# Gated attention and expert layers on one core: other tables of counts for joining the two lanes on each engine

## The chip, the cores and the metric

One core of one Trainium2 chip runs the whole program. The metric is the device time of one execution in microseconds; lower is better. The time before is the median of three executions.

## The reference

Four layers follow one another on an input x of 8 sequences, 256 positions and 128 features. Each layer is an attention sublayer and a feed-forward sublayer, each added to x through a tanh gate after a layer norm:

```python
x = x + tanh(g_xattn[a]) * attention_a(layernorm(x), ctx, ...)
x = x + tanh(g_ffn[a]) * ffn_a(layernorm(x), ...)
```

The attentions of layers 0, 1 and 2 have 16 heads of 8 features; layer 0 applies ReLU to its projections, layer 1 adds an adjacency table and masks by sequence, layer 2 has one shared mask. The attention of layer 3 has a single head of 64 features whose result is tiled sixteen times before the output product. The feed-forwards are: layer 0, eight experts with SELU and a SELU gate network, the two best experts weighted; layer 1, two quantised linear maps with GELU; layer 2, eight experts with SiLU and low-rank additions, the two best; layer 3, sixteen small experts with GELU on slices of 16 features, the two best.

## The kernel before, in words

The eight sequences are worked on two at a time: four turns (i = 0 to 3) of 512 positions. A job is one sublayer of one turn. The 16 attention jobs and the 16 feed-forward jobs each stand in one list, ordered by layer and then by turn (`jobs_of`, L52). Each engine (TensorE, ScalarE, VectorE, GpSimd, SyncE) has two lanes: `a`, all attention jobs one after another, and `f`, all feed-forward jobs one after another. A lane is a Python generator that issues a few instructions and then yields, and `play` (L63) joins the two into the one instruction stream of the engine: it reads a table of words, where `a5` means five steps of lane a and `f3` three steps of lane f, and at the end runs both lanes out. The tables stand, written out, in `ORDER` (L121 to L167), one string for each engine. So the order inside a lane is fixed, and the tables decide only how the lanes are interleaved on each engine. Engines run their streams in order and meet through semaphores, which each step waits for where it needs a result of another engine; the tables change none of these waits.

The order of the jobs ties the lanes: the feed-forward of turn i in layer a needs the attention of the same turn and layer, and the attention of the next layer needs that feed-forward. The attention lane uses PSUM banks 0 to 4, the feed-forward lane banks 5 to 7.

The places that the steps below touch:

- An attention of layers 0 to 2 on TensorE begins with the query and value products (L632, L634), the next job's keys (L615), and then waits for the stacked q and k, which are cut into bf16 parts and moved by DMA, before its score products (L650 bias, L655 scores for the maxima, L679 and L684 scores for the exponentials, L707 values). On ScalarE the exponentials are L1138.
- The class attention of layer 3 is short. TensorE: k, v, q (L776, L778, L783), scores (L790), transposes of the weights (L797), head (L805), output product (L811), transposes of the normalised x (L593). VectorE: copy of v (L1491), maxima (L1495), L1500 and L1502 to scale, copies (L1507), L1510, and the sum into x with the next norm (L1347, L1340, L1321, L1324, L1326, L1334). ScalarE: copies L1153, L1156, L1165, four exponentials L1160, and the copy of the transposes L1070. The square root of the norm is one GpSimd instruction (L393).
- The feed-forward of layer 0: input slices L864, output quarters L845.
- The feed-forward of layer 2 (silu experts): gate logits (L936), then 16 steps of two products (L964, L966), a SiLU on ScalarE (L1235), a product on VectorE (L1698); every second step also has the output product of an expert (L953) and its weighted sum (L1555). At the end come transposes of the gates (L976), the bias product (L981), the sums into x (L1712, L1340), the norm and its transposes (L593).
- The feed-forward of layer 3 (head experts): one product (L994), its bf16 parts on VectorE (L1722 to L1725) which DMAs stack (L522), the logits (L998), the gates on VectorE (L1729 to L1760) which go through DRAM (L527, L506), and 16 gelu steps: four products L1012, four GELUs L1259 through two PSUM banks in turn, one output product L1026 in four parts, one VectorE product L1773 with the gates and one GpSimd addition L548. It ends with the output product L1048.

Functions of ScalarE lie in tables: an exponential after a GELU or a SiLU, or the reverse, has a table load ahead of it, put there when the program is built.

## Time and profile before

| | us |
|---|---|
| median of 3 executions | 1733.57 (1733.03 to 1737.12) |
| the profiled execution's own time | 1737.35 |
| its span, first to last instruction | 1735.5 |
| TensorE matmuls busy | 1286.3 (74%) |
| VectorE busy | 971.0 (56%) |
| ScalarE busy | 788.9 (45%) |
| GpSimd busy | 391.0 (23%) |
| mean granted TensorE clock | 0.830 |

The span is the time between the first and the last instruction of the profiled execution. Times in the rows below are microseconds from the start of the span. PE is TensorE's matmuls, PEld its weight loads, DVE VectorE, ACT ScalarE and POOL GpSimd. A float32 matmul counts as two instructions. What stands in brackets is the idle time of the engine just before the instruction and what ended it. The granted clock is 1.00 at 2.4 GHz and 0.50 at 1.2 GHz.

### The profile page before, as it was taken

The numbers are of one execution on the slowest core, as the hardware profiler recorded it, in microseconds if no ns is written. First come the engines' busy times: TensorE is split into PE (matmuls) and PEld (weight loads), VectorE is DVE, ScalarE is ACT, GpSimd is POOL, SyncE is SP. The second block draws the span as 40 slices with busy tenths as digits, with TensorE's granted clock in tenths as the row PEclk, the third lists the DMA queues.
The fourth block names the chain that finished last, engine by engine and source line by source line (L and its number), as shares of the span: only waits on it lengthen the run. The fifth ranks groups of instructions, "written<-read, shape, count | busy, mean of one in ns | idle before, by whom it ended". The sixth has DMA issues, their size and how long they took to land. (4 is left out here: it accounts for less than half of the span.)

```text
span 1735.5 us, 21148 instructions
## 1 busy us (share of the span) xinstructions
PE 1286.3 (74%) x7708; PEld 644.0 (37%) x7708; DVE 971.0 (56%) x2496; ACT 788.9 (45%) x1128; POOL 391.0 (23%) x456
## 2 busy tenths in 40 slices
PE   2567897979877696647656797897988868575756
PEld 2324464644554362222312344344445531111111
DVE  2346657565787877859673645535544562424242
ACT  0044654727546371523533174372564336373645
POOL 4505020211114043340202002010000025252524
PEclk9768898988989797758568898897999968685959
DMA  8403131231313121020110102001000012222121
GB/s 259 97 9 72 44 79 32 68 67 30 81 50 66 35 66 19 14 48 2 19 19 20 19 2 36 2 19 19 2 1 1 1 30 92 56 72 67 61 73 61
DMA packets 49222, 78.57 MB, mean 45 GB/s; under 512 B 15056, under 2 KB 34272, under 8 KB 48496
## 3 DMA queue, kind: packets, MB, share of 16 engines
q0 software_dynamic: 18752, 34.69, 8.1%
q1 hardware_dynamic: 25616, 25.25, 7.0%
q10 hardware_dynamic: 4752, 17.30, 3.5%
q8 instruction: 61, 1.00, 0.2%
q14 instruction: 41, 0.34, 0.1%
HBM read 52.63 MB, written 2.10 MB: 32 GB/s over the span
## 5 line engine op out<-in xcount | busy, mean ns | idle before, releaser
L1409 DVE TENSOR_REDUCE nm<-ps 128x4 f32<-128x1024 f32 x160 | 190.5, 1220 | 88.0 <-PE ps L655 86.8
L1259 ACT ACTIVATE hT<-ps,w_l_b 128x512 f32<-128x512 f32 x256 | 158.0, 684 | 89.8 <-PE ps L1012 87.1
L455 POOL DMA_DIRECT2D kS<-kp x144 | 81.2, 571 | 452.0 <-PE ps L684 450.0
L845 PEld LDWEIGHTS ps<-l_ring,hT 128*128 128x128 f32 x1152 | 152.8, 204 | 58.6 <-issue 56.6
L845 PE MATMUL ps<-l_ring,hT 128*128 128x128 f32 x1152 | 159.1, 291 | 10.3 <-DVE acc L1555 6.1
L1012 PE MATMUL ps<-ex,w1s 96*128 96x512 bf16 x256 | 106.3, 459 | 76.9 <-ACT hT L1259 40.1
L864 PE MATMUL ps<-xT,l_ring 128*128 128x512 f32 x288 | 156.8, 646 | 2.9 <-DMA l_ring<-in_l_wio 1.2
L1187 ACT ACTIVATE ex<-ps,l_exp_bias 128x512 f32<-128x512 f32 x144 | 99.0, 688 | 116.1 <-PE ps L864 113.7
L1631 DVE SCALAR_TENSOR_TENSOR hT<-ex,rl 128x512 f32<-128x512 f32 x144 | 100.1, 708 | 92.5 <-ACT rl L1188 64.8
L1138 ACT ACTIVATE pT<-ps 128x1024 f32<-128x1024 f32 x128 | 128.2, 1023 | 44.0 <-PE ps L684 43.1
L393 POOL TENSOR_TENSOR rstd<-vare,mhalf 128x4 f32<-128x4 f32 x40 | 43.2, 1081 | 464.9 <-DVE vare L1326 391.0
L1773 DVE SCALAR_TENSOR_TENSOR rl<-ps,w_l_b,l_ring 128x512 f32<-128x512 f32 x64 | 48.0, 750 | 167.1 <-PE ps L1026 145.3
L655 PE MATMUL ps<-kS,qS 48*128 48x256 bf16 x768 | 87.6, 323 | 72.5 <-issue 26.2
L707 PE MATMUL ps<-pT,vA 128*32 128x256 f32 x1536 | 115.9, 429 | 21.1 <-ACT oT L1114 17.6
L1235 ACT ACTIVATE ex<-ps,w_l_bias 128x512 f32<-128x512 f32 x64 | 44.0, 687 | 145.6 <-PE ps L964 145.3
L1188 ACT ACTIVATE rl<-ps,w_l_bi 128x512 f32<-128x512 f32 x144 | 98.7, 686 | 0.0
L1012 PEld LDWEIGHTS ps<-ex,w1s 96*128 96x128 bf16 x256 | 20.5, 100 | 201.6 <-ACT hT L1259 137.9
L1555 DVE SCALAR_TENSOR_TENSOR acc<-ps,gw,acc 128x128 f32<-128x128 f32 x224 | 62.8, 342 | 56.1 <-PE ps L953 45.9
L1026 PE MATMUL ps<-hT,w_l_w 128*32 128x512 f32 x512 | 81.2, 711 | 17.2 <-DVE rl L1773 14.6
L1698 DVE SCALAR_TENSOR_TENSOR hT<-ps,w_l_bias,ex 128x512 f32<-128x512 f32 x64 | 47.9, 749 | 80.1 <-ACT ex L1235 47.0
L1138 ACT ACTIVATE pT<-pT 128x1024 f32<-128x1024 f32 x64 | 67.0, 1055 | 53.4 <-DVE pT L1434 52.6
L684 PE MATMUL ps<-qS,kS 50*128 50x256 bf16 x768 | 80.2, 300 | 12.7 <-DVE pT L1434 6.3
(259 smaller groups left out, 2169.0 us busy)
## 6 DMA issues: line engine op xcount, KB each, us to landing
l_ring<-in_l_wio ACTq DMA_DIRECT2D x33, 512.0 KB, 3.6
l_ring<-f_gate_rows POOLq DMA_DIRECT2D x64, 256.0 KB, 3.6
kS<-kp POOLq DMA_DIRECT2D x144, 64.0 KB, 3.6
qS<-qp SPq DMA_DIRECT2D x144, 64.0 KB
w_l_w<-in_l_w SPq DMA_DIRECT2D x3, 1024.0 KB
ex<-l_ring POOLq DMA_DIRECT2D x24, 128.0 KB, 4.6
pT<-in_l_wo SPq DMA_DIRECT2D x1, 2048.0 KB
m<-in_mask_q POOLq DMA_DIRECT2D x4, 512.0 KB, 4.5
```

What stands on the lines that cost most here:

```text
L455: pool.dma_start(kS[row:row + DH, :, :], kp[64 * g:64 * g + 64, part, :])\
L655: last = pe.matmul(bank(sl + g)[:, qt * S:(qt + 1) * S], qS[row:row + KS, j, at:at + P], kS[row:row + KS, j, b * S:(b + 1) * S], start=not ...
L707: last = pe.matmul(ps[32 * g:32 * g + VW, 4, w % 2 * S:(w % 2 + 1) * S], vA[:, 2 * b + kt, 2 * HP * jj + g, :], pT[:, (2 * w + g // HP) % ...
L845: last = pe.matmul(bank(7)[:, t * P:(t + 1) * P], hT[:, e % 2, fc, t * P:(t + 1) * P], wo[:, fc * P:(fc + 1) * P], start=fc == 0, stop=fc ...
L864: pe.matmul(bank(5 + n % 2), ring[:, k % RING, 0, fc * P:(fc + 1) * P], xT[i][:], start=True, stop=True).then_inc(sem("f0_in"), 1)
L1012: pe.matmul(bank(5 + n % 2), w1s[:, ep * P:(ep + 1) * P], st3[0:KS3, 4 * a + h, :], start=True, stop=True).then_inc(sem("f3_in"), 1)
L1138: act.activation(pT[:, v % NPB, :], scores, ACT.Exp).then_inc(sem("p_ready"), 1)
L1187: act.activation(ex[:, n % 4, :], bank(5 + n % 2), ACT.Exp, bias=l0_exp_bias[:, n:n + 1])
L1188: act.activation(rl[:, n % 4, :], bank(5 + n % 2), ACT.Relu, bias=W["l0_bi"][:, n:n + 1])\
L1259: act.activation(hid3[:, n % 8, :], bank(5 + n % 2), ACT.Gelu, bias=W["l3_b1"][:, ep:ep + 1])\
L1409: ins = dve.tensor_reduce(nm[:, 2 * b:2 * b + 2, :, j].rearrange("p t g -> p g t"), ps[:, sl:sl + 2, :].rearrange("p g (t k) -> p g t k", ...
L1631: dve.scalar_tensor_tensor(hT[:, e % 2, fc, :], ex[:, n % 4, :], ALPHA, rl[:, n % 4, :], ALU.min, ALU.add).then_inc(sem("f0_h"), 1)
```

## The change

Only the strings of `ORDER` for TensorE, ScalarE, VectorE and GpSimd are replaced. SyncE's stays. In the old tables a planner gave the attention lane's steps precedence where both lanes could go on; in the new ones the step with the longest chain of work behind it goes first. The lanes' instructions, their order within a lane, their waits, the buffers and the DMAs are the same; each engine issues the same number of instructions.

```diff
--- before.py
+++ after.py
@@ -120,46 +120,47 @@
 
 ORDER = {
     "PE": (
-        "a108 f6 a5 f4 a3 f5 a f16 a6 f3 a4 f4 a19 f2 a2 f2 a5 f3 a4 f4 a4 f2 a7 f2 a6 f3 a4 f4 a5 f2 a3 f2 a6 f3 "
-        "a6 f4 a5 f4 a4 f3 a3 f6 a2 f10 a2 f2 a5 f2 a3 f a f8 a6 f2 a2 f7 a4 f4 a2 f3 a2 f2 a2 f2 a11 f3 a5 f3 a4 "
-        "f4 a4 f4 a7 f5 a5 f2 a5 f4 a2 f3 a8 f4 a6 f2 a6 f2 a5 f3 a4 f4 a3 f4 a2 f11 a2 f3 a5 f4 a2 f17 a6 f5 a2 "
-        "f a4 f2 a26 f2 a4 f7 a7 f4 a5 f3 a5 f2 a10 f3 a6 f2 a6 f3 a5 f4 a2 f2 a2 f2 a3 f3 a2 f13 a2 f6 a4 f18 a6 "
-        "f4 a4 f3 a2 f4 a17 f4 a5 f3 a2 f5 a15 f4 a6 f a4 f6 a8 f a4 f a15 f9 a5 f2 a2 f5 a f5 a f5 a3 f15 a6 f4 "
-        "a2 f3 a4 f4 a17 f4 a5 f3 a2 f4 a15 f4 a3 f3 a5 f4 a10 f4 a4 f3 a8 f6 a5 f2 a2 f6 a5 f2 a2 f4 a f a f5 a3 "
-        "f5 a19 f4 a2 f3 a5 f2 a4 f2 a28 f2 a4 f7 a8 f2 a19 f2 a8 f4 a f3 a3 f4 a11 f3 a2 f4 a2 f2 a2 f2 a6 f2 "
-        "a20 f4 a2 f3 a7 f2 a5 f2 a41 f3 a3 f10 a14 f4 a2 f2 a2 f a2 f2 a2 f2 a23 f3 a2 f6 a2 f2 a12 f2 a42 f9 a6 "
-        "f6 a4 f2 a4 f5 a4 f3 a2 f2 a9 f5 a5 f5 a7 f5 a4 f3 a4 f2 a5 f2 a5 f6 a2 f2 a8 f5 a6 f5 a9 f2 a4 f8 a7 f7 "
-        "a f a f a2 f2 a4 f7 a6 f5 a4 f3 a2 f2 a4 f5 a4 f3 a2 f2 a12 f5 a7 f5 a8 f2 a5 f4 a3 f2 a4 f2 a8 f5 a6 f5 "
-        "a9 f5 a4 f5 a7 f5 a f3 a f10 a2 f a3 f7 a6 f2 a4 f5 a4 f3 a2 f2 a4 f5 a2 f a3 f4 a4 f5 a5 f5 a6 f5 a4 f3 "
-        "a4 f2 a8 f2 a4 f8 a8 f5 a6 f5 a9 f5 a4 f5 a7 f7 a f a f a2 f2 a4 f5 a f2 a f2 a f6 a f12 a2 f2 a4 f6 a "
-        "f10 a f2 a f5 a f5 a2 f2 a4 f6 a f10 a f2 a f7 a f2 a2 f2 a4 f4 a f4 a f12 a f a f11 a2 f693 "
+        "a108 f6 a5 f4 a3 f5 a f14 a6 f5 a4 f4 a19 f2 a2 f2 a5 f3 a4 f4 a4 f4 a7 f3 a6 f2 a4 f6 a8 f3 a6 f4 a6 f4 "
+        "a5 f3 a4 f4 a3 f4 a2 f12 a2 f a8 f5 a f5 a6 f7 a4 f4 a4 f5 a2 f2 a6 f3 a5 f3 a4 f4 a7 f4 a4 f7 a9 f2 a8 "
+        "f2 a7 f3 a5 f4 a10 f4 a5 f3 a4 f4 a3 f4 a2 f11 a2 f3 a5 f4 a2 f17 a6 f5 a2 f a4 f2 a26 f2 a4 f7 a7 f4 a5 "
+        "f3 a5 f2 a10 f3 a6 f2 a6 f3 a5 f4 a4 f4 a3 f3 a2 f13 a2 f6 a4 f18 a6 f4 a2 f3 a4 f4 a17 f4 a5 f3 a2 f3 "
+        "a2 f2 a13 f4 a6 f a4 f6 a8 f a4 f a15 f2 a5 f7 a2 f4 a f5 a f5 a3 f18 a6 f4 a2 f3 a4 f4 a17 f4 a5 f3 a2 "
+        "f4 a4 f4 a4 f3 a7 f4 a10 f4 a8 f3 a4 f4 a8 f4 a5 f3 a2 f5 a2 f2 a3 f2 a2 f a2 f6 a3 f4 a15 f4 a2 f3 a4 "
+        "f2 a2 f2 a27 f3 a2 f5 a3 f2 a7 f a20 f2 a12 f4 a2 f3 a f2 a f2 a16 f3 a2 f2 a2 f2 a2 f a2 f a2 f2 a12 f2 "
+        "a17 f4 a6 f3 a4 f4 a36 f5 a3 f8 a14 f4 a4 f3 a4 f2 a7 f2 a32 f3 a8 f2 a6 f2 a6 f3 a7 f a9 f2 a6 f7 a6 f2 "
+        "a4 f5 a4 f3 a4 f5 a4 f3 a3 f2 a4 f2 a5 f8 a7 f5 a4 f3 a4 f2 a8 f2 a4 f8 a8 f2 a6 f8 a9 f2 a4 f8 a7 f7 a "
+        "f a f a2 f2 a4 f7 a6 f2 a4 f5 a4 f3 a4 f5 a4 f3 a3 f2 a4 f2 a5 f8 a7 f5 a4 f3 a4 f2 a8 f2 a4 f8 a8 f2 a6 "
+        "f8 a9 f2 a4 f8 a7 f7 a f a f a2 f2 a3 f7 a6 f2 a4 f5 a4 f3 a4 f5 a4 f3 a3 f2 a4 f2 a5 f8 a6 f5 a4 f3 a4 "
+        "f2 a8 f5 a4 f5 a8 f5 a6 f5 a9 f2 a4 f8 a7 f7 a f a f a2 f2 a3 f5 a2 f2 a f10 a f10 a f10 a2 f10 a3 f10 a "
+        "f10 a f10 a f8 a f a f6 a2 f a4 f16 a f18 a f7 a f4 a f29 a2 f4 a3 f2 a f7 a f13 a f7 a f4 a f29 a2 f580 "
     ),
     "ACT": (
-        "a59 f4 a2 f4 a3 f6 a f29 a f3 a2 f5 a2 f2 a2 f3 a5 f3 a4 f5 a7 f2 a6 f6 a6 f5 a3 f2 a7 f3 a3 f26 a4 f3 "
-        "a3 f3 a f24 a f3 a2 f5 a2 f5 a2 f3 a2 f7 a4 f3 a7 f3 a3 f5 a6 f2 a6 f3 a3 f3 a7 f3 a3 f23 a2 f5 a2 f5 a3 "
-        "f24 a5 f2 a2 f4 a2 f2 a4 f2 a10 f6 a6 f3 a6 f3 a3 f5 a7 f2 a3 f26 a2 f6 a3 f36 a f6 a2 f7 a8 f3 a3 f3 a5 "
-        "f4 a2 f a10 f2 a5 f11 a f14 a3 f31 a f8 a2 f5 a6 f3 a3 f5 a2 f2 a5 f3 a4 f6 a4 f7 a4 f3 a5 f12 a4 f9 a "
-        "f8 a13 f2 a5 f2 a12 f2 a6 f a f a2 f13 a5 f a2 f a7 f2 a5 f3 a8 f2 a10 f2 a3 f9 a f4 a8 f4 a14 f2 a31 "
-        "f11 a f2 a4 f2 a4 f4 a4 f2 a10 f2 a6 f2 a6 f2 a6 f2 a7 f2 a f a2 f2 a3 f11 a5 f2 a4 f4 a14 f2 a6 f2 a6 "
-        "f2 a6 f2 a7 f4 a f3 a3 f11 a f4 a4 f2 a4 f4 a7 f2 a7 f2 a6 f2 a6 f2 a6 f2 a7 f2 a f a2 f2 a2 f2 a f a f8 "
-        "a2 f2 a2 f2 a f2 a f6 a2 f2 a2 f2 a f2 a f3 a2 f2 a2 f a f2 a f15 a2 f470 "
+        "a59 f4 a2 f4 a3 f6 a f29 a f3 a2 f5 a2 f2 a2 f6 a5 f5 a4 f2 a7 f6 a6 f5 a6 f5 a3 f3 a7 f5 a3 f21 a2 f3 "
+        "a6 f27 a f7 a2 f3 a2 f3 a2 f10 a13 f3 a6 f5 a6 f2 a3 f3 a3 f3 a7 f5 a3 f21 a2 f5 a2 f5 a3 f24 a5 f2 a2 "
+        "f4 a2 f2 a4 f2 a10 f3 a6 f3 a6 f6 a3 f5 a7 f2 a3 f26 a2 f6 a3 f36 a f6 a2 f7 a6 f3 a5 f3 a5 f4 a2 f a15 "
+        "f10 a f12 a3 f36 a f8 a2 f5 a2 f6 a2 f4 a7 f3 a5 f3 a2 f3 a2 f4 a2 f3 a4 f3 a2 f3 a3 f3 a2 f6 a4 f13 a "
+        "f4 a6 f3 a5 f a15 f2 a9 f a f4 a f2 a2 f6 a f2 a8 f a5 f a5 f3 a6 f a4 f a2 f a5 f a f3 a3 f5 a f5 a4 f "
+        "a4 f a14 f2 a6 f a6 f a14 f2 a5 f9 a f4 a4 f2 a4 f4 a7 f2 a7 f2 a6 f2 a6 f2 a6 f2 a7 f2 a f a2 f2 a3 f9 "
+        "a f4 a4 f2 a4 f4 a7 f2 a7 f2 a6 f2 a6 f2 a6 f2 a7 f2 a f a2 f2 a f9 a f4 a4 f2 a4 f4 a7 f2 a7 f2 a6 f2 "
+        "a6 f2 a6 f2 a7 f2 a f a2 f2 a f2 a2 f a f12 a2 f4 a f4 a f6 a f2 a f4 a4 f17 a f4 a f28 a2 f4 a f2 a f10 "
+        "a f4 a f28 a2 f390 "
     ),
     "DVE": (
-        "a75 f8 a4 f14 a4 f3 a12 f2 a5 f5 a5 f a2 f4 a3 f3 a3 f3 a3 f a f11 a10 f7 a3 f14 a6 f a f2 a3 f5 a4 f3 "
-        "a3 f5 a4 f14 a6 f2 a4 f2 a6 f2 a5 f2 a5 f8 a2 f3 a3 f2 a3 f a3 f a f20 a10 f a3 f11 a6 f4 a4 f6 a4 f3 a3 "
-        "f11 a4 f17 a6 f6 a10 f a5 f a7 f2 a6 f2 a3 f2 a f8 a10 f4 a3 f9 a6 f7 a4 f3 a2 f13 a5 f17 a5 f a6 f2 a6 "
-        "f2 a5 f6 a5 f3 a5 f2 a2 f3 a8 f3 a6 f3 a4 f6 a6 f6 a13 f2 a8 f2 a8 f4 a f8 a3 f4 a2 f3 a5 f13 a7 f5 a10 "
-        "f3 a5 f3 a5 f5 a7 f3 a8 f3 a6 f5 a7 f3 a3 f4 a6 f2 a7 f8 a5 f a6 f2 a3 f5 a2 f4 a f8 a10 f12 a4 f a4 f "
-        "a4 f a7 f a2 f2 a5 f a5 f a4 f a4 f a2 f a6 f a23 f a8 f2 a6 f a2 f a f3 a3 f2 a7 f5 a2 f a2 f a10 f a2 "
-        "f2 a5 f a3 f a7 f a4 f2 a6 f a6 f2 a4 f a33 f a2 f a f3 a10 f5 a4 f a4 f2 a6 f a2 f a5 f2 a5 f5 a12 f a "
-        "f2 a29 f9 a4 f2 a4 f2 a4 f3 a4 f3 a5 f2 a5 f8 a8 f3 a4 f3 a f10 a9 f6 a3 f8 a6 f2 a f7 a3 f a2 f2 a5 f7 "
-        "a4 f2 a4 f2 a2 f2 a4 f3 a7 f3 a5 f8 a12 f2 a f8 a9 f6 a3 f8 a6 f2 a f6 a3 f2 a2 f8 a5 f7 a4 f2 a4 f2 a4 "
-        "f2 a2 f2 a5 f3 a2 f5 a5 f8 a8 f3 a4 f3 a f10 a9 f6 a3 f8 a6 f2 a f7 a3 f a2 f2 a f3 a f2 a f2 a f2 a f2 "
-        "a f2 a f3 a2 f8 a f3 a f2 a f3 a f5 a f3 a2 f3 a2 f5 a f3 a f2 a f3 a f5 a f4 a2 f4 a2 f2 a f a f a f a "
-        "f2 a f a4 f "
+        "a75 f8 a4 f14 a4 f3 a12 f2 a5 f5 a5 f a2 f4 a3 f3 a3 f3 a3 f a f15 a10 f7 a3 f11 a6 f4 a4 f6 a4 f3 a3 f6 "
+        "a4 f10 a4 f2 a4 f2 a6 f2 a2 f2 a5 f4 a3 f7 a4 f2 a3 f a3 f8 a3 f2 a f11 a10 f a3 f11 a6 f4 a4 f6 a4 f3 "
+        "a3 f11 a4 f17 a6 f6 a10 f a5 f a7 f2 a6 f2 a3 f2 a f6 a10 f4 a3 f13 a6 f5 a4 f3 a2 f13 a5 f17 a5 f a2 f4 "
+        "a10 f3 a5 f3 a5 f5 a5 f3 a10 f3 a6 f5 a4 f4 a6 f6 a13 f2 a8 f2 a8 f2 a f8 a3 f4 a7 f18 a5 f a2 f4 a10 f3 "
+        "a5 f3 a5 f5 a5 f3 a2 f3 a4 f3 a4 f2 a6 f3 a4 f4 a6 f4 a6 f3 a7 f3 a5 f3 a3 f2 a3 f3 a3 f6 a2 f2 a f4 a3 "
+        "f6 a7 f6 a2 f a4 f a2 f a6 f a2 f a5 f2 a5 f a5 f a4 f a4 f2 a18 f a13 f3 a8 f a6 f3 a3 f3 a3 f a7 f5 "
+        "a21 f a5 f2 a5 f a4 f a4 f2 a2 f a10 f a6 f3 a27 f a2 f a f3 a10 f5 a4 f a4 f2 a8 f a5 f2 a5 f a12 f a "
+        "f4 a12 f a7 f2 a10 f7 a4 f2 a8 f4 a4 f3 a5 f5 a5 f8 a8 f3 a4 f3 a f10 a9 f6 a3 f8 a6 f2 a f7 a3 f a2 f2 "
+        "a5 f7 a4 f2 a8 f4 a4 f3 a5 f5 a5 f8 a8 f3 a4 f3 a f10 a9 f6 a3 f8 a6 f2 a f7 a3 f a2 f2 a5 f7 a4 f2 a8 "
+        "f4 a4 f3 a5 f5 a5 f8 a8 f3 a4 f3 a f10 a9 f6 a3 f8 a6 f2 a f7 a3 f a2 f2 a f5 a2 f2 a f6 a f8 a2 f6 a2 "
+        "f10 a f16 a f6 a f2 a f7 a f a f2 a3 f5 a f a f2 a f2 a f2 a2 f3 a f3 a2 f3 a f3 a f3 a2 f2 a2 f3 a f3 "
+        "a2 f "
     ),
     "POOL": (
-        "a33 f a10 f a11 f a24 f3 a2 f a4 f a7 f3 a3 f a6 f4 a13 f a9 f a3 f a6 f5 a2 f292 "
+        "a33 f a10 f a11 f a24 f3 a2 f2 a11 f3 a3 f a6 f3 a3 f a10 f a9 f a3 f a2 f a2 f24 a2 f28 a2 f244 "
     ),
     "SP": (
         "a50 f4 "
```

## Rows read from the trace of the kernel before

**Rows 1.** The page: span and instructions.

```profile
span 1735.5 us, 21148 instructions
```

**Rows 2.** TensorE's timeline, layer-2 rounds: start us, us, engine line op out<-in [idle before].

```profile
957.18 2.05 PE L632 MATMUL ps<-xT,w_l_wq 128*128 128x512 f32 x2 [0.73 <-issue]
...
972.42 1.12 PE L964 MATMUL ps<-xT,w_l_w 128*128 128x512 f32 x2 [0.91 <-DVE hT L1698]
...
1068.61 1.78 PE L632 MATMUL ps<-xT,w_l_wq 128*128 128x512 f32 x2
...
1184.90 1.12 PE L632 MATMUL ps<-xT,w_l_wq 128*128 128x512 f32 x2
...
1299.79 1.97 PE L776 MATMUL ps<-cT,w_l_wi 128*64 128x512 f32 x2
```

**Rows 3.** TensorE's timeline, F(3,2): silu steps free and beside A(1,3), A(2,3).

```profile
1321.76 1.13 PE L964 MATMUL ps<-xT,w_l_w 128*128 128x512 f32 x2
...
1324.69 1.13 PE L964 MATMUL ps<-xT,w_l_w 128*128 128x512 f32 x2 [0.94 <-DVE hT L1698]
...
1328.30 1.02 PE L964 MATMUL ps<-xT,w_l_w 128*128 128x512 f32 x2
...
1331.09 1.13 PE L964 MATMUL ps<-xT,w_l_w 128*128 128x512 f32 x2 [0.48 <-DVE hT L1698]
...
1361.17 1.13 PE L964 MATMUL ps<-xT,w_l_w 128*128 128x512 f32 x2
...
1381.75 2.05 PE L953 MATMUL ps<-w_l_w,hT 128*128 128x128 f32 x16
```

**Rows 4.** Timeline of VectorE, then TensorE, from F(3,2)'s end to L994.

```profile
1384.92 0.69 DVE L1347 TENSOR_TENSOR oT<-ps,w_l_bo 128x512 f32<-128x512 f32 x1
...
1387.83 0.75 DVE L1712 SCALAR_TENSOR_TENSOR x<-acc,tg,x 128x512 f32<-128x512 f32 x1
...
1394.25 1.97 PE L776 MATMUL ps<-cT,w_l_wi 128*64 128x512 f32 x2
...
1399.95 1.74 PE L994 MATMUL ps<-xT,w_l_wm 128*128 128x512 f32 x2
```

**Rows 5.** Timeline of TensorE and VectorE: head and loop of F(0,3) and F(1,3).

```profile
1413.63 1.03 PE L1012 MATMUL ps<-ex,w1s 96*128 96x512 bf16 x2 [8.93 <-DMA ex<-l_ring]
...
1432.35 0.75 DVE L1773 SCALAR_TENSOR_TENSOR rl<-ps,w_l_b,l_ring 128x512 f32<-128x512 f32 x1 [0.79 <-DMA l_ring<-f_gate_rows]
...
1481.27 0.75 DVE L1773 SCALAR_TENSOR_TENSOR rl<-ps,w_l_b,l_ring 128x512 f32<-128x512 f32 x1 [1.27 <-PE ps L1026]
...
1488.52 1.12 PE L994 MATMUL ps<-xT,w_l_wm 128*128 128x512 f32 x2 [1.57 <-DVE x L1340]
...
1515.65 0.75 DVE L1773 SCALAR_TENSOR_TENSOR rl<-ps,w_l_b,l_ring 128x512 f32<-128x512 f32 x1 [6.97 <-DMA l_ring<-f_gate_rows]
...
1563.21 0.75 DVE L1773 SCALAR_TENSOR_TENSOR rl<-ps,w_l_b,l_ring 128x512 f32<-128x512 f32 x1 [1.27 <-PE ps L1026]
```

**Rows 6.** Timeline of VectorE and ScalarE: a gelu step, fast and slow.

```profile
1454.72 0.75 DVE L1773 SCALAR_TENSOR_TENSOR rl<-ps,w_l_b,l_ring 128x512 f32<-128x512 f32 x1 [2.32 <-PE ps L1026]
...
1455.01 2.44 ACT L1259 ACTIVATE hT<-ps,w_l_b 128x512 f32<-128x512 f32 x4 [0.63 <-PE ps L1012]
...
1522.93 0.75 DVE L1773 SCALAR_TENSOR_TENSOR rl<-ps,w_l_b,l_ring 128x512 f32<-128x512 f32 x1 [3.63 <-PE ps L1026]
```

**Rows 7.** ScalarE's timeline: a table load in F(3,2) and the next function.

```profile
1312.09 1.28 ACT L1235 ACT_TABLE_LOAD   x1
...
1313.39 0.69 ACT L1235 ACTIVATE ex<-ps,w_l_bias 128x512 f32<-128x512 f32 x1
```

**Rows 8.** TensorE's timeline: A(1,1) waits for its stacks.

```profile
568.15 1.03 PE L655 MATMUL ps<-kS,qS 48*128 48x256 bf16 x8 [7.67 <-issue]
```

**Rows 9.** Windows: busy us (x) of PE, PEld, DVE, ACT, POOL; clock; DMA share, GB/s.

```profile
1439.90:1449.90 10.00, 8.88 (x27) 1.18 (x25) 1.97 (x3) 6.09 (x10) 4.24 (x5) 0.54 0.16 55
...
1528.20:1538.20 10.00, 7.33 (x37) 1.48 (x37) 2.25 (x3) 8.11 (x15) 6.13 (x7) 1.00 0.24 80
```

## The prediction

> Short names: A(i,a) is the attention of turn i in layer a, F(i,a) its feed-forward. Lines are those of the kernel before.
>
> **What bounds the kernel now.** I read the page first for the span, 1735.5 us [rows 1], then the timeline of TensorE for where one job hands over to the next. Two chains carry the time. Up to 1300 us the attention lane never stops: A(1,2), A(2,2) and A(3,2) start their L632 at 957.18, 1068.61 and 1184.90, and A(0,3) its L776 at 1299.79 [rows 2]: rounds of 111.4, 116.3 and 114.9 us, each with one silu F beside it. From there the feed-forward lane is the chain: F(3,2) from about 1304 to 1395, then F(0,3) to F(3,3), four gelu jobs, the last three with nothing beside them. The four short class attentions A(0,3) to A(3,3) stand beside F(3,2) and the head of F(0,3).
>
> I counted both sets of tables through the two lanes, instruction by instruction. At the start of every attention up to A(0,3), TensorE has given the feed-forwards the same number of jobs in both kernels to within 0.1 job. No instruction is added or removed. The big move is at the end: before, A(2,3) is finished, and L776 to L783 of A(3,3) are issued, ahead of F(0,3)'s first matmul (L994). After, L994 comes before A(1,3) has ended, A(2,3) starts in the head of F(0,3) and ends in its gelu loop, and all of A(3,3) lies in that loop. F(1,3) to F(3,3) keep their order.
>
> **Part 1, F(3,2) gets shorter.** A silu step (L964, L966, L1235, L1698) with nothing beside it takes 2.93 us (1321.76 to 1324.69) and one with an L953 takes 3.61 (to 1328.30) [rows 3]. From 1331.09 to 1361.17 there are six steps, three of each kind, 19.6 us free against 30.1 taken: A(1,3) cost 10.5. From 1361.17 to the L953 at 1381.75 four steps, 13.1 free against 20.6: A(2,3) cost 7.5 there [rows 3].
> - A(2,3) gone from it: -7.5.
> - A(1,3) in single pieces with a step or two between them, where each can use the idle part of a step, and its L805 and L811 behind the loop: from 10.5 to 9, -1.5.
> - The tail: from 1384.92 VectorE did A(2,3)'s L1347 to L1326 ahead of F(3,2)'s L1712 at 1387.83 [rows 4], 2.9 us, and then both normalisations together, for whose A(2,3) half I take 0.7: -3.6.
> - L776, L778 and L783 of A(3,3) stood ahead of L994 from 1394.25 to 1399.95 [rows 4], 5.7 us at the lower clock. The copy of xT that L994 waits for in any case ends within that: -5.0.
>
> Sum -17.6; between -12 (A(1,3) costs what it did and the tail gives little) and -20.
>
> **Part 2, F(0,3) gets longer.** Its head, L994 to the first L1773, took 32.4 us (1399.95 to 1432.35) with A(3,3) in it; F(1,3)'s took 27.1 (1488.52 to 1515.65) [rows 4, 5]. After, A(2,3)'s first pieces stand there, most of them inside the 8.9 us in which TensorE waits for the stacking DMA [rows 5]. I put -4.8. The loop, first to last L1773, took 48.9 us in F(0,3) and 47.6 in F(1,3) [rows 5]; -1.3 for what A(3,3) left in it. Now what goes in:
> - All of A(3,3): 10.5, by A(1,3) in the silu loop [rows 3].
> - The second half of A(2,3): 5.
> - Their exponentials. A gelu step is 3.07 us (0.75 busy and 2.32 idle on VectorE), of which ScalarE works 2.44 [rows 6], so it has 0.63 free where a silu step had over 2. Each group of four exponentials there costs two table loads, and from a load's start to the next function it is 1.3 us [rows 7]. Two times 1.3 less 0.63 is 2.0, for two attentions 4.
>
> Loop 19.5, say +20; net of -4.8, -1.3 and +20 about +14. Bounds for the loop: +10 if each of some 12 steps hides 0.6 to 0.8 us, +27 if nothing hides and A(2,3)'s pieces run at half clock, where they take double. POOL's order moves along: A(2,3)'s and A(3,3)'s square roots stand between the gate loads and the adds of L548. If one of them comes late, the attention's last transposes are late, and nothing but the last gelu job's neighbours waits for those: nothing.
> The Trainium skill ("ScalarE: Activation LUTs", section "What ACT_TABLE_LOAD costs") charges a switch with 1.28 us of load and about 1.38 of drain, 2.66. The load agrees with the row here; by the page's sum the four switches in the loop would cost 5 us more. The row decides, with 1.3.
>
> Part 1 and part 2 together: -3.6.
>
> **Part 3, the layer-2 rounds.** A(1,2) hid three silu steps of F(0,2) behind its wait for the stacked q and k (the third, the L964 at 972.42, is seen [rows 2]); its round was the shortest. A(2,2) had two. After, all three rounds have the same words and two steps. So the first grows by 4 (0 to 6), the others trade 0.04 of a job: 0.
>
> **Part 4, earlier.** A(1,1) waits 7.67 us at its first L655 with no F work left to issue [rows 8]. After, one more L864 slice and two L845 quarters, about 3 us, are ahead of it. That work no longer delays A(1,1) later: -2 (-3 to 0). The other moves between 160 and 950 us are shifts of at most 11 us of TensorE work that are undone within a job: 0, plus or minus 3.
>
> **Part 5, table loads.** Counting changes of function in ScalarE's order gives 82 before and 88 after. Two of the six are the loop's, priced above. The other four cost 5.6 if all are exposed and 0 if they fall into waits: +1.
>
> **Sum:** -3.6 +4 -2 +0 +1 = -0.6 us. The profiled execution took 1737.35 us (span 1735.5 and 1.9 around it), 3.8 over the median of 1733.57. On the median: 1733.
>
> **Rivals.**
> 1. *The loop swallows it.* The class attention's pieces fit into the 0.63 us holes of ScalarE and the like ones of TensorE, and the loop grows by 10 or 12, not 20. For it: TensorE works 7.33 of 10 us in the full-clock loop [rows 9]. Against: TensorE and ScalarE hand each gelu to one another through two banks, so a piece between two of them mostly adds itself. Gives 1724.
> 2. *Everything inserted is additive, the slow side.* In the gelu loop every piece and every table load lands on the chain L1026, L1012, L1259: +27, and A(1,3) keeps its 10.5 in F(3,2). For it: A(1,3) did cost 10.5 in a looser loop. Gives 1742. It decides once the loop of F(0,3), first to last L1773, is over 73 us.
> 3. *The clock.* F(0,3)'s and F(1,3)'s loops begin at the lower level; a slow step costs 4.38 (0.75 and 3.63) against 3.07 [rows 6]. If the denser head brings the full clock forward, three steps save 3.9 and A(2,3)'s pieces 4: 1725. Against: with attention work in its head, F(0,3) still had 0.54 between 40 and 50 us after its L994, and F(1,3), with nothing, 1.00 in the same stretch [rows 9]. The Trainium skill ("TensorE: Matmul & The Clock Gate", section "What's actually happening") says that activity lifts the throttle, which speaks for this rival; these two rows don't bear it out.
> 4. *No effect.* The engines wait for each other's semaphores so much that the order hardly matters: 1733.6. Not likely, as 20 us of work change sides of L994.
>
> **How the numbers follow.** What a measurement of this kernel can tell from no change is about 0.3%, 5 us. Near cancellation 0.35 and no effect 0.03: same 0.38. Rival 1 0.25 and rival 3 0.10: faster 0.35. Rival 2 0.27: slower. The forecast is the likeliest case, 1733. The range goes from 1717 (rival 1 with part 1 at its -20 and no loss in part 3) to 1746 (rival 2 with part 3 at +6), as both signs together outweigh the middle; the middle case alone would be 1728 to 1738.
>
> **What the profile after would show.** Right: L994 of F(0,3) about 17 us earlier relative to A(0,3)'s L776, no attention matmul right ahead of it; first to last L1773 of F(0,3) near 68 us; the other three gelu jobs as before; 88 table loads; A(1,2)'s round near 115. Wrong if that loop stays below 60 or goes over 73, if F(3,2) does not shrink by over 12, or if A(0,3)'s L776 moves by over 6 us from its place before, as then the local shifts that I put at zero matter.

## The result: 0.7% faster, from a stretch that the prediction had put near zero

| | before | after |
|---|---|---|
| median of 8 runs, us | 1737.01 (1733.03 to 1745.06) | 1725.38 (1716.30 to 1729.09) |
| ratio after to before, 95% interval | | 0.9928 [0.9903, 0.9954] |
| the profiled execution's own time, us | 1737.35 | 1728.82 |

The ratio is 12.5 us of 1737 (8.0 to 16.9), more than the 0.3% that can be told from no change. The forecast was no change, with 0.35 on faster. 1725 lies in the stated range of 1717 to 1746.

The page of after begins so (lines behind the tables are one number higher than before):

```profile
span 1727.0 us, 21113 instructions
...
PE 1285.0 (74%) x7670; PEld 641.2 (37%) x7708; DVE 978.0 (57%) x2496; ACT 796.8 (46%) x1134; POOL 390.7 (23%) x456
```

ScalarE has six instructions more, the table loads (88 for 82), and 7.9 us more of busy time. The rest is as before: this is order and nothing else. (The page counts 7670 matmuls beside 7708 weight loads, where before has 7708 of both: 38 matmul records are missing from this trace, not from the program.)

TensorE's timeline of after, layer-2 rounds (start us, us, engine line op out<-in [idle before]), answers to [rows 2]:

```profile
944.90 2.05 PE L633 MATMUL ps<-xT,w_l_wq 128*128 128x512 f32 x2 [0.73 <-issue]
...
1057.03 1.92 PE L633 MATMUL ps<-xT,w_l_wq 128*128 128x512 f32 x2
...
1169.32 1.92 PE L633 MATMUL ps<-xT,w_l_wq 128*128 128x512 f32 x2
...
1281.94 1.97 PE L777 MATMUL ps<-cT,w_l_wi 128*64 128x512 f32 x2
```

A(0,3)'s first matmul came at 1299.79 before [rows 2] and comes at 1281.94 now: 17.9 earlier, where the prediction allowed 6 and had +1. Already A(1,2) starts 12.3 earlier.

The tail, in the timelines of TensorE and VectorE of after, answers to [rows 4, 5]:

```profile
1363.18 2.04 PE L995 MATMUL ps<-xT,w_l_wm 128*128 128x512 f32 x2 [0.73 <-issue]
...
1391.20 0.75 DVE L1774 SCALAR_TENSOR_TENSOR rl<-ps,w_l_b,l_ring 128x512 f32<-128x512 f32 x1 [2.77 <-DMA l_ring<-f_gate_rows]
...
1461.49 0.75 DVE L1774 SCALAR_TENSOR_TENSOR rl<-ps,w_l_b,l_ring 128x512 f32<-128x512 f32 x1 [2.14 <-PE ps L1027]
...
1468.99 2.08 PE L995 MATMUL ps<-xT,w_l_wm 128*128 128x512 f32 x2 [1.57 <-DVE x L1341]
```

F(0,3)'s loop, first to last L1774, is 70.3 us (1391.20 to 1461.49) for 48.9 before. The job ran from 1363.2 to 1469.0 in all.

**Where the 8.5 us between the two spans lie.** From each job's first matmul on TensorE to the next one's, in both traces (us). F(3,3) is taken to its last L1048, 4.5 us before the end of the span in both:

| stretch | before | after | difference |
|---|---|---|---|
| start to A(0,1) | 446.5 | 447.0 | +0.5 |
| A(0,1) to A(1,2): five rounds | 510.7 | 497.9 | -12.8 |
| A(1,2) to A(0,3): three rounds | 342.6 | 337.0 | -5.6 |
| A(0,3) to F(3,2) | 4.2 | 3.6 | -0.6 |
| F(3,2) to F(0,3)'s L994 | 96.0 | 77.6 | -18.4 |
| F(0,3) | 88.6 | 105.9 | +17.3 |
| F(1,3), F(2,3), F(3,3) | 81.9, 81.9, 78.6 | 85.4, 85.5, 82.6 | +3.5, +3.6, +4.0 |

The tail did the large swap that was forecast, and the last three gelu jobs, which were to stay as they were, took 11 us more. The gain is ahead of the tail. Up to 6 us of the 18 can be chance of the two executions, though: e5_wait and e12_wait_again below are one code, run on two chips, and their A(0,2) took 97.4 and 94.4, their A(2,2) 116.4 and 113.4. Before's execution had the longer length of both rounds.

### The profile page after: what moved, and what is told of

Same layout as the page of the kernel before. It is cut to its first block, busy times and chain, and to the rows that moved or that the text cites. A ratio compares the mean times of both kernels' runs of the same rounds, so it can differ in the third digit from the quotient of the medians.

```text
span 1727.0 us, 21113 instructions
## 1 busy us (share of the span) xinstructions
PE 1285.0 (74%) x7670; PEld 641.2 (37%) x7708; DVE 978.0 (57%) x2496; ACT 796.8 (46%) x1134; POOL 390.7 (23%) x456
## 4 chain that ended last, share of the span: by engine, by line
PE 53%; DVE 21%; issue 8%; ACT 8%; DMA 5%; POOL 4%; SPq 1%; POOLq 0%; ACTq 0%; DVEq 0%
PE ps L846 7%; PE ps L865 6%; DVE nm L1410 5%; PE ps L708 4%; PE ps L1027 4%; PE ps L965 3%; PE ps L1013 3%; PE ps L954 3%; PE ps L651 3%; PE ps L967 3%; PE ps L656 2%; ACT hT L1260 2%; PE ps L685 2%; PE ps L680 2%; DVE pT L1435 2%
## 5 line engine op out<-in xcount | busy, mean ns | idle before, releaser
L1260 ACT ACTIVATE hT<-ps,w_l_b 128x512 f32<-128x512 f32 x256 | 158.9, 684 | 98.5 <-PE ps L1013 95.4
L1188 ACT ACTIVATE ex<-ps,l_exp_bias 128x512 f32<-128x512 f32 x144 | 99.2, 689 | 119.2 <-PE ps L865 117.5
L1774 DVE SCALAR_TENSOR_TENSOR rl<-ps,w_l_b,l_ring 128x512 f32<-128x512 f32 x64 | 48.0, 750 | 157.8 <-PE ps L1027 133.7
L1027 PE MATMUL ps<-hT,w_l_w 128*32 128x512 f32 x512 | 88.2, 768 | 16.9 <-DVE rl L1774 14.3
```

What stands on the lines that cost most here:

```text
L1027: last = pe.matmul(ps[32 * h:32 * h + 32, 7, :], W["l3_w2"][:, k % NEP, :], hid3[:, (4 * k + h) % 8, :], start=True, stop=True)
L1188: act.activation(ex[:, n % 4, :], bank(5 + n % 2), ACT.Exp, bias=l0_exp_bias[:, n:n + 1])
L1260: act.activation(hid3[:, n % 8, :], bank(5 + n % 2), ACT.Gelu, bias=W["l3_b1"][:, ep:ep + 1])\
```

## The experiments

Each kernel joins stretches of the two tables, except where said. A stretch begins and ends at a point (steps of lane a, steps of lane f) that both tables pass on that engine. The diffs below give TensorE's points; the other engines are cut at the same places of the work.

**e1_tail**: after's words from A(0,3) on.

```diff
 PE: before's words from (0, 0) to (1237, 799)
-PE: before's words from (1237, 799) to the end
+PE: after's words from (1237, 799) to the end
```

> The tables of before up to the start of A(0,3), those of after from there on. Nothing before A(0,3) changes, so its L776 stays near 1299.8 us. Theory (the end cancels itself): L936 of F(3,2) to L994 of F(0,3) goes from 96.0 to about 78 us, L994 to F(1,3)'s L994 from 88.6 to about 106, and the total is within 3 us of the kernel before, unless the clock's steps fall otherwise on the last three gelu jobs (82.0 us each before, 85.5 after). Rival (the end brings the gain and the front is chance): 8 us faster or more.

Measured: ratio 1.0004 [0.9976, 1.0032], 1739.68 beside 1739.94. In its profile F(3,2) to L994 takes 76.1, F(0,3) 103.5, the last three gelu jobs 85.1, 85.6 and 83.4. So the tail is worth nothing that can be told from zero, as parts 1 and 2 had it, and the rival falls.

**e2_front**: the complement.

```diff
-PE: before's words from (0, 0) to (1237, 799)
+PE: after's words from (0, 0) to (1237, 799)
 PE: before's words from (1237, 799) to the end
```

> The tables of after up to the start of A(0,3), those of before from there on. Theory (the gain is all in the front): A(0,3)'s L776 near 1282 us as after, F(3,2) and F(0,3) as before, total 1735 - 18 = about 1717 to 1720, faster than the kernel after. Rival (the end brings the gain): no change against before.

Measured: 0.9927 [0.9902, 0.9952], 1727.21 beside 1739.94: the whole gain, 12.7 us (8 to 17), and not more than after's, so the expected 1717 to 1720, taken from two profiles, was too much. In its profile F(1,3), F(2,3) and F(3,3) take 84.1, 85.6 and 83.4 with before's tail, so such lengths need no new order of the tail.

**e3_rounds**: after's words in the layer-2 rounds only.

```diff
 PE: before's words from (0, 0) to (930, 535)
-PE: before's words from (930, 535) to (1237, 799)
+PE: after's words from (930, 535) to (1237, 799)
 PE: before's words from (1237, 799) to the end
```

> The tables of after only from the start of A(1,2) to the start of A(0,3), before's elsewhere. Theory from the two profiles: the rounds of A(1,2), A(2,2), A(3,2) go from 111.4, 116.3, 114.9 to about 112, 112.5, 113, in sum 5 us less. Rival (my recorded part 3): the first round grows to 115.5 and the sum by 4 us, and the 5 us seen after come from where the clock's steps fell.

Measured: 1.0007 [0.9985, 1.0030], that is -2.6 to +5.2 us. Its profile has 112.3, 112.5 and 112.9 for the three rounds, 337.7 us. The 5 us less of the theory lie outside the interval. The 4 us more of the rival lie inside it, but the first round did not grow to 115.5.

**e4_mid**: after's words from A(0,1) to A(1,2).

```diff
 PE: before's words from (0, 0) to (425, 273)
-PE: before's words from (425, 273) to (930, 535)
+PE: after's words from (425, 273) to (930, 535)
 PE: before's words from (930, 535) to the end
```

> The tables of after only from the start of A(0,1) to the start of A(1,2), before's elsewhere. Theory from the two profiles: A(1,1)'s round 5 us shorter, A(2,1)'s 5 us, A(3,1) and A(0,2) 2 to 3 together, so A(1,2)'s L632 at 945 instead of 957 and the total 12 us less. Rival (my recorded part 4): 2 to 3 us less, the rest was chance of that run.

Measured: 0.9931 [0.9908, 0.9953]. These five rounds, the four of layer 1 and the first of layer 2, hold the whole gain, 12.0 us (8.2 to 16.0), as the theory had it.

**e5_wait, e6_body, e7_later** divide that stretch at A(1,1)'s first scores and at A(2,1)'s start.

```diff
 PE: e5_wait
-before's words from (425, 273) to (528, 368)
+after's words from (425, 273) to (528, 368)
 PE: e6_body
-before's words from (528, 368) to (625, 434)
+after's words from (528, 368) to (625, 434)
 PE: e7_later
-before's words from (625, 434) to (930, 535)
+after's words from (625, 434) to (930, 535)
```

> The tables of after only from the start of A(0,1) to the first scores of A(1,1); before's everywhere else. Theory (a): the 12 us of the middle stretch are the sum of three separate savings, and this one is feed-forward work of F(0,1)'s neighbourhood done while A(1,1) waits for its stacked q and k; it is worth about 3 us: about 1737 against 1740, and A(2,1) starts 3 us earlier relative to A(1,1) than before. Theory (b): everything comes from this wait, since it sets the phase of all that follows: -12 us. Theory (c): the wait is only moved (what is done in it was hidden anyway): within 1 us of before.

> The tables of after only from A(1,1)'s first scores to the start of A(2,1). Theory (a): VectorE is the busiest engine of this round (85 of 107 us) and was idle 9 us in waits for A(1,1)'s first scores in several groups; after's order keeps it fed, worth 2 to 3 us alone, as the wait ahead of it is still there: about 1737.5. Theory (b), all from the wait at the first scores: no gain here, within 1 us of before. Theory (c), all from the body: -6 us or more.

> The tables of after only from the start of A(2,1) to the start of A(1,2): three more rounds of layer 1 and the first of layer 2. Theory (a): VectorE idled 22 us of A(2,1)'s round in waits for its own short operations (rstd, att_part, o_ps) and 16 in the run of the middle kernel, and one round later A(0,2)'s lost few more: worth 6 to 7 us alone, about 1733.5. Theory (b), the first wait sets the phase of all: within 1 us of before.

Measured: e5_wait 0.9932 [0.9902, 0.9962], e6_body 0.9982 [0.9954, 1.0009], e7_later 0.9968 [0.9944, 0.9993]. In us that is -11.8 (its theory (b)), -3.1 and -5.6 (near their theories (a)). The three add up to -20, more than e4_mid's -12, and e5_wait's profiled execution (1737.43) shows A(2,1) no earlier than before (653.4 for 653.3). So e5_wait ran again.

**e12_wait_again**: e5_wait's code, on another chip (each ratio is to before on the same chip).

```diff
 PE: e5_wait's words, unchanged
```

> e5_wait once more, same code, as its time (9 runs, ratio 0.9932) and its profile disagree: the profiled execution took 1737.43 and shows A(2,1) starting where it does before. Theory (a), the gain of e5_wait is small (0 to 5 us) and its runs were a lucky sample: ratio between 0.997 and 1.0, and in the profile A(0,1) and A(1,1) together take 206 to 209 us. Theory (b), the gain is real and its profiled execution was the odd one: ratio 0.993 again, and the profile shows where 10 us are gained.

Measured: 0.9984 [0.9959, 1.0010], inside theory (a)'s bounds. In its profile A(0,1) and A(1,1) take 206.3 together, as in e5_wait's (206.4) and before's (206.6). VectorE's 7.46 us wait for A(1,1)'s first scores is 0.36 in both, so the wait is filled. A(1,1)'s round alone is 104.6 in both, 2.8 less than before's 107.4, and A(0,1)'s, with fewer matmuls in it (559 for 577), is 101.8 and 101.7 for 99.2. But A(0,1) took from 98.5 to 104.3 in the profiles with before's own words there, so a profile can't place 3 us in it. The two intervals of one code hardly overlap: a ratio from 9 to 12 runs is too narrow a thing to rest 5 us on. What filling the wait is worth stays open: -11.8 by one ratio, -2.8 by the other, about -7 by their mean. With -2.8 the three parts add up to -11.5 us, about e4_mid's -12, and with the mean to -16.

**e9_two**: e5_wait and e6_body together.

```diff
 PE: before's words from (0, 0) to (425, 273)
-PE: before's words from (425, 273) to (625, 434)
+PE: after's words from (425, 273) to (625, 434)
 PE: before's words from (625, 434) to the end
```

> The tables of after from the start of A(0,1) to the start of A(2,1) (the two short stretches of e5_wait and e6_body together), before's elsewhere. In the profiles at hand A(0,1) and A(1,1) together take 206 to 209 us under before's tables and 201.7 to 205.4 under after's, and A(2,1) 101.7 against 96.4. Theory (a), a shorter round for each of A(1,1) and A(2,1), by its own tables: this kernel is 4 to 5 us faster than before, and A(2,1) still takes 101.7. Theory (b), what e5_wait's time says: all 12 us come from the wait's neighbourhood, so 12 us faster. Theory (c): without A(2,1)'s own part the gain is lost in its round (106 as in e6_body): 0 to 1 us.

Measured: 0.9983 [0.9958, 1.0007], -3 us (-7.3 to +1.2), between (a) and (c); (b)'s 12 us fall. Its profile says more than its time: A(0,1) and A(1,1) take 203.3 together, 3.3 less than before, and A(2,1), with before's words, 106.1 in place of 101.7. That gives the saving back, as (c) had it. Why before's words take 4.4 longer there behind after's body stays open.

**The rounds of the profiled executions**, from first matmul to first matmul (us), say it best. A(0,1) and A(1,1) are added, since after's words move work across the border between them.

```
words of A(0,1)+A(1,1), of A(2,1)   A(0,1)+A(1,1)              A(2,1)
before, before                      206.6 206.3 209.0          101.7 101.7 101.7       before, e1, e3
wait filled, before                 206.4 206.3                101.8 101.7             e5, e12
body only, before                   207.0                      106.0                   e6
after, before                       203.3                      106.1                   e9
before, after                       214.3                       96.8                   e7
after, after                        201.8 205.4 204.4 201.7     96.4  96.2  96.4  96.4  after, e2, e4, e8
```

A(2,1) costs 5.3 us less with after's words. Behind after's body it did so in four executions out of four, and alone, behind before's words (e7_later), 4.9: its own words do it. That is also what e7_later's time says (-5.6). The granted clock is not the reason: with before's words it was from 0.72 to 0.76 over this round (before, e1, e3, e5, e12), and the round took 101.6 to 101.8 in all five.

For A(0,1) and A(1,1) the evidence is thinner. e10_less_dve and e11_less_pe below leave these two rounds as before, and had 205.9 and 209.8. So before's words gave 205.9 to 209.8 in five executions and 214.3 in e7_later's, after's 201.7 to 205.4 in five. Between the two fives that is 4 less on average, with no overlap, but with a spread as large as the saving. Neither the filled wait alone (206.4, 206.3) nor the body alone (207.0) shows it; only the two together do. With after's words in all three rounds both savings stand: 9 of the 12 us. The other 3 have no place: A(3,1) is 105.0 before and 104.8 after, and A(0,2)'s 94.9 for 97.4 is reached by before's words too.

**What the two rounds wait for.** Windows over these rounds (busy us (x) of PE, PEld, DVE, ACT, POOL; granted clock; DMA share, GB/s), before:

```profile
545.70:653.10 107.40, 84.66 (x596) 53.57 (x595) 84.97 (x249) 52.81 (x77) 30.55 (x28) 0.89 0.24 55
653.10:754.80 101.70, 64.12 (x450) 29.24 (x449) 78.14 (x146) 32.95 (x46) 35.82 (x33) 0.72 0.13 27
754.80:859.80 105.00, 65.17 (x419) 27.91 (x419) 78.09 (x130) 46.85 (x65) 21.96 (x24) 0.66 0.10 16
```

and after:

```profile
545.30:648.80 103.50, 88.28 (x630) 57.43 (x629) 89.52 (x257) 54.33 (x81) 31.70 (x29) 0.92 0.22 57
648.80:745.20 96.40, 61.87 (x432) 26.69 (x435) 79.39 (x141) 35.53 (x51) 35.52 (x33) 0.77 0.14 28
745.20:849.90 104.70, 61.77 (x416) 26.94 (x421) 77.27 (x128) 44.07 (x61) 21.92 (x24) 0.70 0.10 16
```

VectorE is as busy as TensorE in A(1,1)'s round, and busier in the next two. It was idle 22.4 us of A(1,1)'s round (107.40 less 84.97) and 23.6 of A(2,1)'s; now 14.0 and 17.0. VectorE's timeline at A(1,1)'s first scores, before, is the other side of the wait of [rows 8]:

```profile
568.90 0.43 DVE L1406 CUSTOM_DVE_ANT_0 ps<-ps,m 128x256 f32<-128x256 f32 x1 [7.46 <-PE ps L655]
```

TensorE's and VectorE's groups of A(1,1)'s round before (busy us, mean ns | idle before, ended by):

```profile
L655 PE MATMUL ps<-kS,qS 48*128 48x256 bf16 x64 | 7.2, 332 | 14.1 <-issue 7.7 <-DVE nm L1406 6.4
...
L1434 DVE TENSOR_TENSOR pT<-ps,bfull 128x1024 f32<-128x1024 f32 x16 | 19.4, 1220 | 4.5 <-PE ps L684 4.2
```

and after:

```profile
L656 PE MATMUL ps<-kS,qS 48*128 48x256 bf16 x64 | 6.6, 307 | 5.2 <-DVE nm L1407 5.1
...
L1435 DVE TENSOR_TENSOR pT<-ps,bfull 128x1024 f32<-128x1024 f32 x16 | 19.2, 1214 | 0.3 <-PE ps L685 0.3
```

The wait for the stacks is gone, as part 4 said. But e5_wait and e12_wait_again have it filled too and their two rounds together are no shorter. What they lack is the body of the round, where VectorE's additions of the bias no longer wait for TensorE's scores (4.5 to 0.3) and TensorE waits 1.3 less for the maxima. e6_body has the body without the filled wait, and its two rounds (207.0) are no shorter either:

```profile
L655 PE MATMUL ps<-kS,qS 48*128 48x256 bf16 x64 | 7.0, 324 | 12.6 <-issue 7.5 <-DVE nm L1406 5.1
...
L1434 DVE TENSOR_TENSOR pT<-ps,bfull 128x1024 f32<-128x1024 f32 x16 | 19.2, 1215 | 0.3 <-PE ps L684 0.3
```

So each wait goes with its own words, and the rounds get shorter only where both are gone.

The waits of A(2,1)'s round that changed most are at its end. Groups of VectorE, then TensorE, before:

```profile
L1566 DVE TENSOR_TENSOR cols<-cols,rstd 128x4 f32<-128x4 f32 x3 | 0.5, 160 | 4.7 <-POOL rstd L393 4.7
...
L1347 DVE TENSOR_TENSOR oT<-ps,w_l_bo 128x512 f32<-128x512 f32 x1 | 0.7, 692 | 2.6 <-PE ps L765 2.6
...
L760 PE MATMUL ps<-w_ident,att 128*128 128x128 f32 x4 | 1.1, 435 | 4.3 <-DVE att L1450 4.3
```

and after:

```profile
L1567 DVE TENSOR_TENSOR cols<-cols,rstd 128x4 f32<-128x4 f32 x3 | 0.5, 155 | 1.1 <-POOL rstd L394 1.1
...
L1348 DVE TENSOR_TENSOR oT<-ps,w_l_bo 128x512 f32<-128x512 f32 x1 | 0.7, 691 | 0.6 <-PE ps L766 0.6
...
L761 PE MATMUL ps<-w_ident,att 128*128 128x128 f32 x4 | 0.7, 287 | 0.5 <-DVE att L1451 0.5
```

VectorE waited 4.7 us for GpSimd's roots in the feed-forward of layer 1 and TensorE 4.3 for the attention's normalised heads; now 1.1 and 0.5. The same words have the same waits in the other profiles: 4.7 to 5.2 and 4.3 to 4.9 in e1, e3, e5 and e12, 1.1 and 0.5 in e2, e4, e7 and e8. In e6 and e9, whose A(2,1) took 106, they are 4.0 and 2.8, so the 4.4 us more of that round lie elsewhere. That these waits are what the 5.3 us consist of is argued from this agreement; no run took one of them away by itself.

**e10_less_dve and e11_less_pe** ask whether VectorE, TensorE or a chain through both bounds the rounds of A(2,1) and A(3,1). Both have before's words. e10_less_dve leaves the second half of the keys out of the maxima, e11_less_pe leaves the bias out of the second half of each score bank (the cuts show the main line of each).

```diff
 e10_less_dve, maxima:
+    row = ps[:, sl:sl + 2, :].rearrange("p g (t k) -> p g t k", t=2)
     ...
-    ps[:, sl:sl + 2, :].rearrange("p g (t k) -> p g t k", t=2),
+    row[:, :, :, 0:P] if a == 1 else row,
 e11_less_pe, scores_for_max:
-    pe.matmul(bank(sl + g), ident_b[:], part.rearrange("p t k -> p (t k)"), ...
+    pe.matmul(bank(sl + g)[:, 0:n_t * S], ident_b[:], part[:, 0:n_t].rearrange(...   # n_t = 1 if a == 1
```

> before, in which VectorE takes each row's largest score of layer 1 in turns 2 and 3 over the first 128 keys only (leaves out the other 128): about 0.6 us less in each of 16 reductions, 9.7 us of VectorE work less in each of the rounds of A(2,1) and A(3,1), nothing else changed. Theory (a), VectorE is what bounds these rounds (78 of 101.7 and 78 of 105 us busy): each gets 7 to 10 us shorter, the whole 14 to 20 us. Theory (b), a chain of all engines in turn bounds them, in which each reduction stands once: the same amount here, so e11_less_pe tells (a) from (b). Theory (c), TensorE bounds them: less than 3 us in each.

> before, in which TensorE adds layer 1's bias in turns 2 and 3 to half of each score bank only (256 columns of 512 per product, 64 products, L650): about 10 us of TensorE work less in each of the rounds of A(2,1) and A(3,1), as much as VectorE loses in e10_less_dve, and on the same path. Theory (a), VectorE bounds these rounds: less than 3 us in each, the whole within 6 us of before. Theory (b), a chain through both engines: 5 to 10 us in each, as in e10_less_dve. Theory (c), TensorE bounds: 8 to 10 here and under 3 there.

Measured: e10_less_dve 0.9952 [0.9931, 0.9974], -8.3 us; A(2,1) 99.6 (-2.1), A(3,1) 99.3 (-5.7), in a profiled execution that was the fastest of its ten. e11_less_pe 1.0003 [0.9980, 1.0026]; A(2,1) 99.4 (-2.3), A(3,1) 103.7 (-1.3). VectorE's group over A(3,1) in e10_less_dve:

```profile
L1410 DVE TENSOR_REDUCE nm<-ps 128x4 f32<-128x512 f32 x16 | 11.0, 690 | 12.1 <-PE ps L655 12.1
```

and before:

```profile
L1409 DVE TENSOR_REDUCE nm<-ps 128x4 f32<-128x1024 f32 x16 | 19.3, 1222 | 8.4 <-PE ps L655 8.3
```

8.3 us of VectorE work went and 5.7 of them came off the round; the wait for the scores grew by 3.7. In e11_less_pe the product of the bias fell like this over A(3,1) (by form; in the row before it was 20.7 us, 456 ns each):

```profile
L651 PE MATMUL ps<-b1q,ident_b 128*128 128x256 bf16 x64 | 14.8, 378 | 24.6 <-DMA qS<-qp 17.2 <-DVE nm L1412 7.4
```

and its windows over A(2,1) and A(3,1):

```profile
656.30:755.70 99.40, 59.09 (x447) 29.84 (x447) 77.89 (x146) 32.84 (x46) 35.78 (x33) 0.67 0.13 27
755.70:859.40 103.70, 61.53 (x417) 29.25 (x418) 78.01 (x130) 46.83 (x65) 21.95 (x24) 0.62 0.10 16
```

5.9 us of work went from that product in A(3,1), not 10, and 3.6 from TensorE as a whole (65.17 to 61.53); over A(2,1) it was 5.0 (64.12 to 59.09). The granted clock of the two rounds was 0.67 and 0.62, under the 0.72 to 0.76 and 0.66 to 0.71 of the profiles with before's words and full work. So VectorE bounds A(3,1) to about two thirds (5.7 of 8.3), near theory (a) of both runs. In A(2,1) the 2.1 of e10_less_dve are far from the 7 to 10 of (a) and (b), and the 2.3 of e11_less_pe under the 5 to 10 of (b): neither engine's amount of work alone bounds it. A chain through both is what is left, and it is argued, not shown. After's words, which remove nothing, save more in A(2,1) (5.3) than either removal (2.1, 2.3).

**e8_best**: after's words to F(0,3)'s first product; then A(2,3) in the head of F(0,3) and A(3,3) in the head of F(1,3).

```diff
 PE, the last words (a cut; DVE and POOL change at the same places):
-a4 f16 a f18 a f7 a f4 a f29 a2 f4 a3 f2 a f7 a f13 a f7 a f4 a f29 a2 f580
+a5 f15 a f12 a f7 a f29 a2 f118 a5 f15 a f12 a f7 a f29 a12
 ACT:
-a4 f17 a f4 a f28 a2 f4 a f2 a f10 a f4 a f28 a2 f390
+a4 f a f8 a f32 a2 f81 a2 f a f8 a f32 a12
```

> The tables of after up to F(0,3)'s first product; behind it A(2,3) stands in the head of F(0,3) (where TensorE waits about 9 us for the stacking DMA and then for the gate rows) and A(3,3) in the head of F(1,3), none of either in a gelu loop. Theory (a): the heads have room, the loop has not: the loop of F(0,3) goes from 70 us back to 49 to 52, F(1,3)'s head grows by at most 3, and the whole takes 12 to 15 us less than after, 1711 to 1715 against 1726. Theory (b), the pieces in a head delay the gates by what they saved in the loop (VectorE, which makes the bf16 parts and the gates, is what the head waits for): head of F(0,3) 10 us longer, head of F(1,3) 8 us longer, whole within 4 us of after. Theory (c): the heads are free but the clock is at its lower level longer: a gain of only 5 to 8 us.

Measured: 0.9844 [0.9812, 0.9877], 1714.70 beside 1739.30: 27 us (21 to 33) under before, from six runs. Over after's ratio that is 0.9915, some 15 us (an estimate from the two intervals: 7 to 22), theory (a). The profiled execution (1704.77) was the fastest of the six. Its timeline of VectorE and TensorE:

```profile
1396.99 0.75 DVE L1774 SCALAR_TENSOR_TENSOR rl<-ps,w_l_b,l_ring 128x512 f32<-128x512 f32 x1 [7.03 <-DMA l_ring<-f_gate_rows]
...
1442.90 0.75 DVE L1774 SCALAR_TENSOR_TENSOR rl<-ps,w_l_b,l_ring 128x512 f32<-128x512 f32 x1 [1.27 <-PE ps L1027]
...
1449.79 2.08 PE L995 MATMUL ps<-xT,w_l_wm 128*128 128x512 f32 x2 [1.57 <-DVE x L1341]
...
1482.71 0.75 DVE L1774 SCALAR_TENSOR_TENSOR rl<-ps,w_l_b,l_ring 128x512 f32<-128x512 f32 x1 [6.35 <-DMA l_ring<-f_gate_rows]
...
1536.56 1.13 PE L995 MATMUL ps<-xT,w_l_wm 128*128 128x512 f32 x2 [1.57 <-DVE x L1341]
```

F(0,3)'s loop is 45.9 us and its head 34.0 (1363.02 to 1396.99), for 28.0 in after. F(1,3)'s head is 32.9, for 27.1 before: 5.8 longer, where (a) allowed 3, while the loop came out under (a)'s 49 to 52. F(0,3) and F(1,3) take 86.8 each, 173.6 for after's 191.3. A head still waits some 7 us for the gate rows with A(3,3) in it. A class attention costs 6 or 7 us in a head. In after's loop, A(3,3) and the rest of A(2,3) cost 21.

## Why the prediction was right in the tail and wrong ahead of it

**Part 1 held.** F(3,2) became 18.4 us shorter, predicted 17.6, with L994 clear of A(2,3) and A(3,3). Its four terms were not measured one by one.

**Part 2 held in its loop, a little low in sum.** The loop was to come near 68 us and is 70.3, +21.4 for +20 less 1.3; the head was to lose 4.8 and went from 32.4 to 28.0, a loss of 4.4. F(0,3) is +17.3 for +14. Part 1 and part 2 together came to -1.1 (predicted -3.6). Rival 1 falls: the holes of the gelu step do not swallow the pieces. Rival 2's point, a loop over 73, is not reached. L994 comes 81.2 us behind A(0,3)'s L776 for 100.2, 18.9 earlier, as the 17 of the forecast had it.

A table load in the loop, from ScalarE's timeline of after:

```profile
1424.59 1.28 ACT L1161 ACT_TABLE_LOAD   x1
1425.89 0.47 ACT L1161 ACTIVATE pT<-ps,colsa 128x256 f32<-128x256 f32 x1
```

From the load's start to the next function it is again 1.30, by which the loop's sum was made, and the loop came out 2.7 us over it (+21.4 for 20 less 1.3, +18.7). By the Trainium skill's 2.66 for a switch ("ScalarE: Activation LUTs", "What ACT_TABLE_LOAD costs") the four switches would have put 5 us on that sum, which is about as far off on the other side; so the loop's length decides nothing here. The row does: it agrees with the Trainium skill's 1.28 for the load and shows no drain behind it.

**That the last three gelu jobs stay as before failed.** They were +3.5, +3.6 and +4.0 in the profiled execution. Their length goes with the clock, and not with the order within them. The granted clock of F(1,3) from 20 to 50 us behind its first product, before:

```profile
1508.50:1518.50 10.00, 6.04 (x21) 0.89 (x22) 0.94 (x2) 2.53 (x4) 3.60 (x6) 0.50 0.46 138
1518.50:1528.50 10.00, 8.73 (x27) 1.14 (x27) 2.25 (x3) 5.82 (x10) 3.90 (x5) 0.55 0.21 73
1528.50:1538.50 10.00, 7.55 (x38) 1.56 (x38) 2.25 (x3) 8.11 (x14) 6.26 (x8) 1.00 0.24 80
```

and after:

```profile
1489.00:1499.00 10.00, 5.48 (x22) 0.81 (x20) 1.44 (x2) 2.78 (x5) 3.60 (x6) 0.50 0.44 129
1499.00:1509.00 10.00, 9.29 (x34) 1.22 (x26) 1.77 (x3) 5.07 (x8) 3.75 (x4) 0.50 0.25 83
1509.00:1519.00 10.00, 8.35 (x36) 1.35 (x34) 1.98 (x3) 7.29 (x12) 5.30 (x6) 0.74 0.17 55
```

The same loop of the same words reaches 2.4 GHz 40 us behind L994 in the one and about 45 in the other. e2_front had such long jobs with the old tail (F(2,3) 85.6, with 0.74 between 40 and 50 us), and e1_tail had them and its time was that of before. So a profile of one execution over-reads them; the times put the whole tail at 0.7 us (-4 to +6). The Trainium skill ("TensorE: Matmul & The Clock Gate", "What's actually happening") says that the point where the clock rises varies from run to run of one kernel. These traces agree: in e5_wait and e12_wait_again, one code on two chips, the clock was 0.73 and 0.56 between 30 and 40 us behind F(1,3)'s L994, and the job took 80.3 and 81.8. On one chip and with the same words in the tail, F(3,3) took 82.5 (e9), 78.7 (e10), 83.9 (e11) and 78.9 (e12).

**Rival 3 was half right, and its half is not where the gain is.** In F(0,3) the full clock did come forward. Between 40 and 50 us behind L994 it was 0.54 before [rows 9] and is 1.00 after:

```profile
1403.10:1413.10 10.00, 8.26 (x46) 2.35 (x44) 7.67 (x15) 7.41 (x12) 6.33 (x7) 1.00 0.18 64
```

e1_tail has 1.00 there too, but so has e2_front, with before's tail: the denser head is not needed for it. In after the clock fell again later in the loop, with the attention in it (0.78 between 60 and 70 us), and the loop still grew by 21.4. In the last three jobs it rose later, not earlier. The measured 1725 is what rivals 1 and 3 gave (1724, 1725): a coincidence, since the tail, in which both had the gain, gave none. That 1725 lies in the range is luck in the same way, since the lower end of the range was rival 1's.

**Part 3 had the wrong sign in the profiles, and no effect in the times.** The three rounds were to grow by 4. They are 337.0 us in after and 337.7 in e3_rounds, while before's words gave 338.9 (e9_two) to 342.7 (e5_wait). Timed alone they are within -2.6 and +5.2. A(1,2)'s round was to come near 115 and is 112.1, from 111.4, and with before's words it took 109.7 to 111.5 in the other profiles: the missing silu step cost some 1 to 2 us, not 4. A(2,2) and A(3,2), put at 0, lost 4.0 and 2.3 in the profile, of which 3 are within what A(2,2) varies by with the same words.

**Part 4 is the step that failed.** "The other moves between 160 and 950 us are shifts ... undone within a job: 0, plus or minus 3" and A(1,1)'s wait at -2. The runs put this stretch at -12 (e4_mid, 8.2 to 16.0). The wait was read rightly. What filling it is worth alone stays open: e5_wait and its repeat gain 11.8 and 2.8 us by their times and nothing that their profiles can place. The term that failed is the zero for the shifts: inside A(2,1)'s round alone they give 5.3 us (e7_later by its time 5.6), and in A(0,1) and A(1,1), with the wait filled, some 4. There VectorE had 22 (A(1,1)) and 24 us (A(2,1)) idle. I read TensorE's timeline alone there, and counted steps per job. That the time comes from how the two lanes mesh there is shown by these runs; by which wait, is not. That the counts agree at each job's start says only that the rounds hold the same work, not that they take the same time. Which of the shifted steps within A(2,1) makes its 5.3 us stays open: every run exchanged the words of the engines together and of the whole round.

**Part 5** counted the loads rightly (88). Four of the six more lie ahead of A(0,3), two in the tail (e2_front has 86, e1_tail 84). The four had +1 and can't be told from zero. At the 1.3 us of [rows 7] they would cost 5.2 if all were exposed, not 5.6; likewise rival 2's 1742 with part 3 at +6 makes 1744, not the 1746 of the range.

The sum -0.6 was thus made of two large terms that cancelled as said, and of a middle term that was short by some 10 us.

## What to carry to other kernels

Where two streams are joined, equal counts of work at the borders of a job do not make its inside equal: for each round, read the idle time of the busiest engine and what ends it, before putting a shift at zero. A saving in one round is kept only if the next one's order can take it, so test neighbouring stretches together. Put short independent work where an engine waits for a DMA (here the head of a job) and not in a loop whose engines hand each item to one another.

## What was not expected of the hardware

Identical words don't give a round one length: A(2,2) took 116.2 to 116.6 in five profiles with before's words and 113.4 in five others, A(0,2) 97.4 in two and 93.3 to 95.1 in the rest, and F(3,3) 78.6 to 83.9. The one code of e5_wait and e12_wait_again, on two chips, had both lengths of A(2,2) and of A(0,2); whether the chip decides it stays open. A(3,1) did the opposite: 105.0 in five profiles with before's words in it and in A(2,1) (before, e1, e3, e5, e12), while its granted clock was between 0.66 and 0.71. So in this round a lower granted clock did not make the round longer. With less TensorE work the clock was lower still (0.62 over A(3,1)), and 64 products with half their columns took 378 ns each for 456.
